# Norm, stack transfers, masked product and weight split of an eight-core attention chain

## The chip, the cores and the metric

One Trainium2 chip, all eight cores; each core computes one batch element, and the cores exchange nothing. The metric is the device time in microseconds of the slowest core. All values are fp32.

## The reference, cut to what it computes

Four stages in a row on x (8, 256, 512) with a context c (8, 256, 512):

```python
# L0: attention over conv1x1 projections, 16 heads of 16, 512 positions
x = Wo @ attn(Wq @ x, Wk @ c, Wv @ c) + bo + x
# L1: cross attention, 16 heads of 32, then an MLP (M1)
n = layer_norm(x, ln1_w, ln1_b)
x = x + attn(n @ q_w + q_b, c @ k_w + k_b, c @ v_w + v_b, key_mask) @ cproj_w + cproj_b
x = x + gelu(layer_norm(x, ln2_w, ln2_b) @ fc_w + fc_b) @ proj_w + proj_b
# L2: relative attention, 16 heads of 64, queries, keys and values from x and c, then a norm
# L3: self attention (L3S), cross attention (L3C), MLP (M3), 16 heads of 32, each after its own layer norm
scores = scores * mask - 10000.0 * (1.0 - mask)      # L3S and L3C only
probs  = softmax(scores)
```

## The kernel before, in words

Each engine walks one list of steps, `PLAN`, and does its own part of each step, so the order of the plan is the order of every engine's instructions. The stages are L0, L1, M1, L2, L3S, L3C and M3. A product of two fp32 operands is done as three TensorE products of their high and low parts (`product`, L407 to L411). Weights come in pieces of 1024 (some 512) columns per partition, one load of up to 512 KB each, into four raw slots, from the queue of SyncE (SP), which issues every DMA of the kernel. Pool makes the high part (L795) and the low part (L798) of a piece; for `DVE_PIECES` (12 to 33 and 72 to 87: the MLP weights and some of L2's) VectorE makes the high part instead (step `whigh`, L999), and Pool the low. `with_weights` (L304) puts the `load` of a piece before the step that uses the fifth piece before it, and `whigh` three pieces ahead. A load into a raw slot waits until the piece that held the slot has been split.

An attention stage of 32-wide heads (L1, L3S, L3C) runs 16 score units in two chunks of eight. A chunk's q or k comes out of PSUM, is split in high and low parts by ACT (L850) and VectorE (L1046) into `chunk_parts`, is spilled to a scratch tensor in DRAM (L728, two DMAs of 256 KB, one for each half of the chunk) and read back into `q_stack` or `k_stack` (L696) in the order in which the scores want it: for each half, four DMAs of 128 KB, one for each block of 32 partitions. q lays its parts out as high, high, low, low and k as high, low, high, low, so each part is read twice. SP issues a chunk's read when it comes to the next chunk's spill, or to the next `v` or score step. Unit 0 waits for the first half of chunk 0, unit 4 for its second, unit 8 and unit 12 for those of chunk 1. Some chunks don't go through DRAM but are laid out by TensorE with selection matrices: q0 of L1 and L3C, q0 and k0 of L3S. So k0, k1 and q1 of L1 and L3C and k1 and q1 of L3S go through DRAM. The chunk of a slot can be overwritten by ACT only when its spill has landed (L841 to L845).

The stages with context keys (L1, L3C) start by `from_context`: k of chunk 0, its part, v, the layer norm of the rows, then the turning of the normalised rows by TensorE transposes (L1279). The layer norm (`norm`) is bn_aggr on VectorE, Sqrt on ACT (L926, with a table load), reciprocal (L1021) and two row blocks of subtract and multiply (L1023) on VectorE. TensorE issues idle transposes ahead of and behind the turning (`keep_clock`, L1217: 18 ahead except in L3S, 16 behind).

The softmax of a masked unit in L3S and L3C is, on VectorE, score times scale times `mask_mul` from PSUM into `probs` in SBUF (L1097), then for each tile a masked maximum out of `probs` (L1100), which writes score plus mask back and a `neg_max`; ACT takes the exponent from `probs` (L880). L1 has no product, and its maximum reads the score bank in PSUM.

Of the kernel before, what the change touches and what calls it, by code (L numbers as in the profile page):

```python
# [48 lines left out]
PIECE = 1024  # L49
PROB_SLOTS = 5  # L50
# [138 lines left out]
def make_plan():  # L189
# [4 lines left out]
    def from_context(st):  # L194

        return ([("k", st, 0), ("ktake", st, 0), ("v", st, 0), ("norm", st, 0), ("vtake", st, 0), ("kpart", st, 0)]
                + prologue(st)[1:] + chunk("k", st, 1))
# [106 lines left out]
def with_weights():  # L304

    used_at = []
    for at, (kind, st, i) in enumerate(STEPS):
        index = [0, 1] if kind == "out" and not st.conv else [i]
        used_at += [at for j in index if (st.name, "o" if kind == "out" else kind, j) in PIECES]
    first = {}  # L310
    for n, ld, _, _ in PIECES.values():
        first.setdefault(ld, n)
    ahead = {}
    for ld, n in first.items():
        ahead.setdefault(used_at[max(0, n - LOAD_AHEAD)], []).append(("load", None, ld))
    for n in DVE_PIECES:
        ahead.setdefault(used_at[n - HIGH_AHEAD], []).append(("whigh", None, n))

    for at, (kind, st, _) in enumerate(STEPS):
        if kind == "csplit" and st is not L0:  # L320
            C_SPLITS[min(n for n, use in enumerate(used_at) if use > at) + SPLIT_SLOTS - 1] = st
    return [step for at, own in enumerate(STEPS) for step in ahead.get(at, []) + [own]]
# [42 lines left out]
SPILLS = [sum(key not in SPREAD for key in list(CHUNK)[_n % 2:_n + 1:2]) for _n in range(len(CHUNK))]  # L365
SECONDS = [sum(key[1] not in ("l0", "l2") and key not in SPREAD for key in list(CHUNK)[_n % 2:_n + 1:2])
# [35 lines left out]
def raw(ap):  # L402

    return ap.bitcast(F32)
# [9 lines left out]
def program(nc, t, out):  # L414
    with ExitStack() as ctx:
# [9 lines left out]
        def sem(name):  # L425
# [12 lines left out]
        stats, mean_var, rstd = sb("stats", [P, 2, 6]), sb("mean_var", [P, 2, 2]), sb("rstd", [P, 2])  # L438
        std, eps_col = sb("std", [P, 2]), sb("eps", [P, 1])
# [29 lines left out]
                                                   (P, 2, BANK) if name in ("l0", "l2") else (2, 2, P, ROWS), F32).ap()  # L469
# [13 lines left out]
        stacked_second = {(kind, s): sem(f"stacked_second_{kind}{s}") for kind in "qk" for s in range(2)}  # L483
        stats_ready, xn_ready, x_high, x_low = sem("stats_ready"), sem("xn_ready"), sem("x_high"), sem("x_low")
# [93 lines left out]
        def second_stack_count(which, st, c):  # L578

            late = 16 * 8 if which == "q" and c % 2 == 1 else 0  # L580
            upto = ATTENTIONS[:ATTENTIONS.index(st) + 1]
            return late + 16 * 4 * sum(s.head_dim == 32 and (which, s.name, c % 2) not in SPREAD for s in upto)
# [19 lines left out]
        def stack_count(which, st, c):  # L602

            total = 0
            for kind, s, i in PLAN:
                if kind == which and i % 2 == c % 2 and (kind, s.name, i) not in SPREAD:
                    total += 16 * {16: 8, 32: 4, 64: 2}[s.head_dim]
                    if s is st and i == c:
                        return total
            raise KeyError((which, st.name, c))  # L610
# [17 lines left out]
        with nc.Block() as block:  # L628
            @block.sync
            def _(sp):  # L630
# [27 lines left out]
                def stack(kind, st, c):  # L658
# [31 lines left out]
                    elif st.head_dim == 32:  # L690

                        for b in range(2):
                            if b == 1:
                                sp.wait_ge(spilled_second[n % 2], 16 * SECONDS[n])
                            for s in range(4):
                                sp.dma_start(dst[32 * s:32 * s + 32, b * 1024:(b + 1) * 1024].rearrange("r (j n) -> r j n", j=4),  # L696
                                             src[parts[s], b].rearrange("(j r) n -> r j n", r=32)
                                             ).then_inc(done if b == 0 else stacked_second[kind, c % 2], 16)
# [12 lines left out]
                for kind, st, i in PLAN:  # L711
# [4 lines left out]
                    if kind in ("qpart", "kpart"):  # L716
# [9 lines left out]
                        else:  # L726
                            for b, done in enumerate((spilled[n % 2], spilled_second[n % 2])):
                                sp.dma_start(dst[:, b].rearrange("s p n -> p s n"), src[:, :, b * ROWS:(b + 1) * ROWS]).then_inc(done, 16)  # L728
# [39 lines left out]
            def _(pool):  # L768
# [13 lines left out]
                for n, ld, at, cols in PIECES.values():  # L782
# [15 lines left out]
                    nc.gpsimd.tensor_tensor(low, src, raw(high), ALU.subtract).then_inc(w_ready, 1)  # L798

            @block.scalar  # L800
            def _(act):
                for kind, st, i in PLAN:
# [121 lines left out]
                    elif kind == "norm":  # L924
                        act.wait_ge(var_ready, norm_stages.index(st) + 1)
                        nc.scalar.activation(std[:, :], mean_var[:, :, 1], ACT.Sqrt, bias=eps_col[:, 0:1]).then_inc(std_ready, 1)  # L926

            @block.vector
            def _(dve):
# [42 lines left out]
                for kind, st, i in PLAN:  # L972
# [41 lines left out]
                    elif kind == "norm":  # L1014
# [7 lines left out]
                        for e in range(2):  # L1022
                            ins = nc.vector.tensor_scalar(xn[:, e, :], x[:, e, :], mean_var[:, e, 0:1], rstd[:, e:e + 1],  # L1023
                                                          ALU.subtract, ALU.mult)
                            ins.then_inc(xn_ready, 1)
# [57 lines left out]
                    elif kind == "soft":  # L1083
# [12 lines left out]
                        if st.mask == "score":  # L1096
                            linked(nc.vector.scalar_tensor_tensor(sm, s, st.scale, mask_mul[:, :, :], ALU.mult, ALU.mult))  # L1097
                        for e in range(st.unit_tiles):

                            ins = nc.vector.tensor_tensor_reduce(  # L1100
                                sm[:, e, :], s[:, e, :] if st.mask == "key" else sm[:, e, :],
# [95 lines left out]
            def _(pe):  # L1197
# [71 lines left out]
                for kind, st, i in PLAN:  # L1269
                    if kind == "turnx" and i == 0:  # L1270
                        banks = ps_xt
                        if st is not L3S:
                            keep_clock(IDLE_NORM)
                        for e in range(2):

                            pe.wait_ge(xn_ready, 2 * norm_stages.index(st) + e + 1)
# [5 lines left out]
                        keep_clock(IDLE_TURNED, ps_mix)  # L1282
# [345 lines left out]
```

## Time and profile before

| | |
|---|---|
| median of the runs shown | 655.69 us (649.1 and 662.28) |
| the profiled execution | 653.52 us |
| its span, slowest core (3) | 651.7 us |
| spans of the other cores | 639.0 to 647.6 us |
| mean granted clock | 0.939 to 0.951 |
| busy: TensorE, VectorE, ACT, Pool | 87%, 62%, 48%, 41% of the span |
| DMA | 84.00 MB, 129 GB/s over the span |

The times in a row are microseconds from the start of the span of core 3. Every view is of one execution; the last number of a plain timeline row is a count of like instructions, and the bracket behind it is the idle time of the engine just ahead and what ended it. The stages lie at about 0 to 112 (L0), 112 to 172 (L1), 172 to 233 (M1), 233 to 445 (L2), 445 to 520 (L3S), 520 to 590 (L3C) and 590 to 652 (M3).

### The profile page before, as it was taken

What the parts mean: (1) busy time and instruction counts of PE and PEld (TensorE: products, weight loads), DVE (VectorE), ACT (ScalarE), POOL (GpSimd) and SP (SyncE); (2) the same over time, 40 slices, a digit from 0 to 9 for tenths busy, and PEclk for the clock granted to TensorE, in tenths of its full rate; (3) what the DMA queues carried; (4) which work ended last, traced back from release to release, by engine and by line L of the source; (5) the groups of instructions that cost most, each with busy time, mean ns of one, the idle gap of its engine ahead of it and who ended that gap; (6) DMA issues with size and microseconds to landing.
All of it is one profiled execution on the core that took longest, in us unless ns stands there. A gap on an engine that the chain in (4) does not pass through costs nothing.

```text
span 651.7 us, 11517 instructions; the slowest of 8 cores (639.0 to 651.7 us)
## 1 busy us (share of the span) xinstructions
PE 566.9 (87%) x4170; PEld 454.7 (70%) x4170; DVE 401.6 (62%) x830; ACT 314.3 (48%) x794; POOL 268.3 (41%) x151
## 2 busy tenths in 40 slices
PE   1899999977789979999999997987976897778997
PEld 0666677964579969887886885657863586546996
DVE  4688885665566674546547445545579466976442
ACT  2598994465442214546436345423465433773221
POOL 5532001520347878564462462210626082103684
PEclk9999999987899979999999999897997699779999
DMA  8190500496036554968748749000481417802350
GB/s 230 58 206 18 131 1 3 102 252 181 2 96 181 174 181 130 263 173 215 196 131 217 193 140 240 10 2 1 140 218 48 146 59 213 214 2 65 112 180 32
DMA packets 37959, 84.00 MB, mean 129 GB/s; under 512 B 4240, under 2 KB 19216, under 8 KB 37904
## 3 DMA queue, kind: packets, MB, share of 16 engines
q1 hardware_dynamic: 37904, 83.28, 46.3%
q8 instruction: 34, 0.56, 0.4%
q14 instruction: 21, 0.17, 0.1%
HBM read 70.15 MB, written 13.11 MB: 128 GB/s over the span
## 4 chain that ended last, share of the span: by engine, by line
PE 66%; DVE 13%; DMA 8%; issue 6%; ACT 4%; SPq 2%; ACTq 0%; DVEq 0%
PE in L409 9%; PE in L410 9%; PE in L411 9%; PE turn L1413 7%; PE mix L1448 6%; PE score L1397 5%; PE in L1448 3%; PE score L1385 3%; DMA scratch_q_l<-chunk_parts 2%; DMA q_stack<-scratch_q_l 2%; DVE probs L1100 2%; PE score L409 2%; PE score L411 2%; PE score L410 2%; DVE probs L1097 2%
## 5 line engine op out<-in xcount | busy, mean ns | idle before, releaser
L798 POOL TENSOR_TENSOR w_low<-w_raw,w_high 128x1024 fp32r<-128x1024 f32 (+1 forms) x88 | 205.8, 2344 | 126.4 <-DVE w_high L999 122.2
L795 POOL TENSOR_SCALAR w_high<-w_raw 128x1024 fp32r<-128x1024 f32 (+1 forms) x50 | 50.9, 1017 | 237.9 <-PE in L411 159.8
L880 ACT ACTIVATE probs<-score,neg_max 128x512 f32<-128x512 f32 x128 | 88.9, 695 | 36.0 <-DVE neg_max L1088 35.0
L1413 PE MATMUL turn<-ident,probs 128*128 128x128 f32 x560 | 90.7, 288 | 9.0 <-ACT probs L880 8.5
L1413 PEld LDWEIGHTS turn<-ident,probs 128*128 128x128 f32 x560 | 72.0, 148 | 24.9 <-ACT probs L880 12.4
L1088 DVE TENSOR_REDUCE neg_max<-score 128x1 f32<-128x512 f32 x128 | 84.2, 681 | 4.5 <-PE score L1397 4.1
L890 ACT ACTIVATE turned<-turn 128x512 f32<-128x512 f32 x105 | 62.5, 595 | 45.5 <-PE turn L1413 45.4
L880 ACT ACTIVATE probs<-probs,neg_max 128x256 f32<-128x256 f32 x96 | 47.8, 499 | 33.2 <-DVE neg_max L1100 33.2
L1448 PE MATMUL mix<-turned,v 128*32 128x128 f32 (+2 forms) x608 | 58.3, 365 | 4.3 <-issue 2.2
L1397 PE MATMUL score<-k_stack,q_stack 128*128 128x512 f32 x128 | 45.3, 438 | 3.5 <-DMA q_stack<-scratch_q_l 3.5
L409 PE MATMUL in<-c_high,w_high 128*128 128x256 f32 (+1 forms) x100 | 30.8, 308 | 15.4 <-DVE c_low L1003 14.5
L850 ACT ACTIVATE chunk_parts<-in,cols 128x256 fp32r<-128x256 f32 (+1 forms) x32 | 15.6, 524 | 58.5 <-PE in L411 39.1
L999 DVE CAST w_high<-w_raw 128x1024 fp32r<-128x1024 f32 x38 | 41.4, 1116 | 3.5 <-DMA w_raw<-in_weights 3.5
L409 PE MATMUL in<-x_high,w_high 128*128 128x256 f32 (+1 forms) x132 | 39.5, 300 | 3.3 <-DVE x_low L1008 3.3
L1391 PE MATMUL score<-k_stack,q_stack 128*128 128x256 f32 x96 | 25.0, 349 | 19.1 <-DVE neg_max L1100 6.6
L1046 DVE SCALAR_TENSOR_TENSOR chunk_parts<-in,cols,chunk_parts 128x256 fp32r<-128x256 f32 (+1 forms) x32 | 16.5, 545 | 36.4 <-ACT chunk_parts L850 36.4
L410 PE MATMUL in<-x_low,w_high 128*128 128x256 f32 (+1 forms) x132 | 38.8, 294 | 0.0
L411 PE MATMUL in<-x_high,w_low 128*128 128x256 f32 (+1 forms) x132 | 38.8, 294 | 0.0
L1110 DVE COPY turned<-turn 128x512 f32<-128x512 f32 x35 | 24.1, 690 | 23.4 <-PE turn L1413 23.0
L1448 PEld LDWEIGHTS mix<-turned,v 128*32 128x32 f32 (+1 forms) x608 | 23.5, 124 | 21.3 <-issue 15.5
L1385 PE MATMUL score<-k_stack,q_stack 128*128 128x512 f32 x64 | 31.1, 488 | 3.7 <-ACT probs L880 2.4
L1391 PEld LDWEIGHTS score<-k_stack,q_stack 128*128 128x128 f32 x96 | 16.1, 211 | 25.9 <-issue 9.8
(182 smaller groups left out, 1423.3 us busy)
## 6 DMA issues: line engine op xcount, KB each, us to landing
w_raw<-in_weights SPq DMA_DIRECT2D x83, 512.0 KB, 6.6
k_stack<-scratch_k_l SPq DMA_DIRECT2D x14, 512.0 KB, 7.4
scratch_k_l<-chunk_parts SPq DMA_DIRECT2D x8, 512.0 KB, 3.9
scratch_q_l<-chunk_parts SPq DMA_DIRECT2D x8, 512.0 KB, 3.7
q_stack<-scratch_q_l SPq DMA_DIRECT2D x14, 256.0 KB, 7.4
k_stack<-scratch_k_l SPq DMA_DIRECT2D x24, 128.0 KB, 5.8
k_stack<-scratch_k_l3c SPq DMA_DIRECT2D x16, 128.0 KB, 6.4
bias_row<-in_bias_rows SPq DMA_DIRECT2D x5, 256.0 KB, 7.5
```

The source lines that it names most:

```text
L409: nc.tensor.matmul(out, lhs[0], rhs[0], start=start, stop=False)
L410: nc.tensor.matmul(out, lhs[0], rhs[1], start=False, stop=False)
L411: return nc.tensor.matmul(out, lhs[1], rhs[0], start=False, stop=stop)
L795: nc.gpsimd.tensor_scalar(high, src, 1.0, 1.0, ALU.mult, ALU.mult).then_inc(w_high, 1)
L798: nc.gpsimd.tensor_tensor(low, src, raw(high), ALU.subtract).then_inc(w_ready, 1)
L880: ins = nc.scalar.activation(probs[:, u % PROB_SLOTS, e * st.keys:(e + 1) * st.keys], src[:, e * st.keys:(e + 1) * st.keys], ACT.Exp, scal ...
L890: nc.scalar.activation(turned[:, u % TURNED_SLOTS, :], turn_bank(st, i)[:, :], ACT.Copy).then_inc(kept_act, 1)
L1088: nc.vector.tensor_reduce(neg_max[:, u % MAX_SLOTS, 0:st.unit_tiles], s, AX.X, ALU.max, negate=True).then_inc(maxed, 1)
L1385: ins = nc.tensor.matmul(bank[:, :], q_stack[:, h % 2, a + tile * P:a + (tile + 1) * P], ks[:, a:a + COLS], start=True, stop=True)
L1397: ins = nc.tensor.matmul(bank[:, :], qs[:, b:b + P], ks[:, a:a + COLS], start=e == 0, stop=e == 1)
L1413: ins = nc.tensor.transpose(turn_bank(st, i)[:, a:a + P], probs[:, u % PROB_SLOTS, b:b + P], ident[:, :])
L1448: ins = nc.tensor.matmul(dst, v_sb[:, a:a + st.wide], moving, start=(part == 0 and j == 0), stop=(part == st.per_tile - 1 and j == st.key_ ...
```

## The change

- In `from_context` the order becomes k, v, norm, ktake, kpart, vtake, which puts Sqrt ahead of ktake and vtake on ACT.
- `with_weights` gets `late()`: in L1, L3S and L3C a load whose place lies between the first q step and score unit 4 goes to just before score unit 4, and a `whigh` so placed before unit 10 goes there. That moves three loads of L1 and one whigh, five loads of L3S, and three loads and one whigh of L3C.
- The scratch tensors of 32-wide heads are laid out (2, 2, 32, 4, 256). A chunk's spill becomes four DMAs of 128 KB in place of two of 256 KB, a half of k one read of 512 KB and a half of q two of 256 KB in place of four of 128 KB each; every read repeats its source by an added front dimension of step 0 and count 2.
- Pool's low part is made in instructions of 256 columns: four for a piece of 1024.
- The score times mask product is written in place in PSUM, and the masked maximum reads it there.
- Row block 1 of the norm goes to ACT (scale rstd, bias -mean * rstd, which VectorE makes in a new instruction of one column); block 0 stays on VectorE.
- The 18 idle transposes ahead of the turning stay in the MLPs alone; the 16 behind it go in L1 and L3C.

```diff
@@ make_plan @@
-        return ([("k", st, 0), ("ktake", st, 0), ("v", st, 0), ("norm", st, 0), ("vtake", st, 0), ("kpart", st, 0)]
+        return ([("k", st, 0), ("v", st, 0), ("norm", st, 0), ("ktake", st, 0), ("kpart", st, 0), ("vtake", st, 0)]
@@ with_weights @@
+    def late(at, unit):
+
+        for st in (L1, L3S, L3C):
+            end = STEPS.index(("score", st, unit))
+            if STEPS.index(("q", st, 0)) <= at < end:
+                return end
+        return at
+
-        ahead.setdefault(used_at[max(0, n - LOAD_AHEAD)], []).append(("load", None, ld))
+        ahead.setdefault(late(used_at[max(0, n - LOAD_AHEAD)], 4), []).append(("load", None, ld))
-        ahead.setdefault(used_at[n - HIGH_AHEAD], []).append(("whigh", None, n))
+        ahead.setdefault(late(used_at[n - HIGH_AHEAD], 10), []).append(("whigh", None, n))
@@ SP, stack reads @@
-                            for s in range(4):
-                                sp.dma_start(dst[32 * s:32 * s + 32, b * 1024:(b + 1) * 1024].rearrange("r (j n) -> r j n", j=4),
-                                             src[parts[s], b].rearrange("(j r) n -> r j n", r=32)
-                                             ).then_inc(done if b == 0 else stacked_second[kind, c % 2], 16)
+                            end, at = done if b == 0 else stacked_second[kind, c % 2], slice(b * 1024, (b + 1) * 1024)
+                            if kind == "k":
+                                sp.dma_start(dst[:, at], src[b].rearrange("s r j n -> (s r) (j n)").unsqueeze(0).to_broadcast([2, 64, 1024])
+                                             ).then_inc(end, 16)
+                            else:
+                                for s in range(2):
+                                    sp.dma_start(dst[64 * s:64 * s + 64, at], src[b, s].rearrange("r j n -> r (j n)").unsqueeze(0)
+                                                 .to_broadcast([2, 32, 1024])).then_inc(end, 16)
@@ SP, spill @@
-                                sp.dma_start(dst[:, b].rearrange("s p n -> p s n"), src[:, :, b * ROWS:(b + 1) * ROWS]).then_inc(done, 16)
+                                for s in range(2):
+                                    sp.dma_start(dst[b, s].rearrange("r j n -> j r n"), src[:, s, b * ROWS:(b + 1) * ROWS]
+                                                 ).then_inc(done, 16)
@@ Pool @@
-                    nc.gpsimd.tensor_tensor(low, src, raw(high), ALU.subtract).then_inc(w_ready, 1)
+                    for part in range(0, cols, LOW_PIECE):
+                        at_part = slice(part, part + LOW_PIECE)
+                        ins = nc.gpsimd.tensor_tensor(low[:, at_part], src[:, at_part], raw(high)[:, at_part], ALU.subtract)
+                    ins.then_inc(w_ready, 1)
@@ ACT, norm @@
+                        act.wait_ge(shift_ready, norm_stages.index(st) + 1)
+                        nc.scalar.activation(xn[:, 1, :], stage_x(st)[:, 1, :], ACT.Identity, bias=neg_mean[:, 0:1],
+                                             scale=rstd[:, 1:2]).then_inc(xn_act, 1)
@@ VectorE, norm @@
-                        for e in range(2):
-                            ins = nc.vector.tensor_scalar(xn[:, e, :], x[:, e, :], mean_var[:, e, 0:1], rstd[:, e:e + 1],
-                                                          ALU.subtract, ALU.mult)
-                            ins.then_inc(xn_ready, 1)
+                        nc.vector.scalar_tensor_tensor(neg_mean[:, 0:1], mean_var[:, 1, 0:1], -1.0, rstd[:, 1:2], ALU.mult, ALU.mult
+                                                       ).then_inc(shift_ready, 1)
+                        nc.vector.tensor_scalar(xn[:, 0, :], x[:, 0, :], mean_var[:, 0, 0:1], rstd[:, 0:1],
+                                                ALU.subtract, ALU.mult).then_inc(xn_ready, 1)
@@ VectorE, soft @@
-                            linked(nc.vector.scalar_tensor_tensor(sm, s, st.scale, mask_mul[:, :, :], ALU.mult, ALU.mult))
+                            linked(nc.vector.scalar_tensor_tensor(s, s, st.scale, mask_mul[:, :, :], ALU.mult, ALU.mult))
-                                sm[:, e, :], s[:, e, :] if st.mask == "key" else sm[:, e, :],
+                                sm[:, e, :], s[:, e, :],
@@ PE, turnx @@
-                        if st is not L3S:
+                        if isinstance(st, Mlp):
                             keep_clock(IDLE_NORM)
-                            pe.wait_ge(xn_ready, 2 * norm_stages.index(st) + e + 1)
+                            pe.wait_ge(xn_act if e else xn_ready, norm_stages.index(st) + 1)
-                        keep_clock(IDLE_TURNED, ps_mix)
+                        if st not in (L1, L3C):
+                            keep_clock(IDLE_TURNED, ps_mix)
```

## Rows read from the trace of the kernel before

**Rows 1.** The page: busy time of each engine, share of the span, instructions.
```profile
PE 566.9 (87%) x4170; PEld 454.7 (70%) x4170; DVE 401.6 (62%) x830; ACT 314.3 (48%) x794; POOL 268.3 (41%) x151
```

**Rows 2.** The page: the chain that ended last, shares by engine.
```profile
PE 66%; DVE 13%; DMA 8%; issue 6%; ACT 4%; SPq 2%; ACTq 0%; DVEq 0%
```

**Rows 3.** Stretches: busy PE, PEld, DVE, ACT, POOL; PEclk, DMA share, GB/s.
```profile
134.00:152.00 18.00, 11.48 (x70) 9.88 (x74) 10.70 (x46) 11.12 (x37) 2.37 (x1) 0.81 1.00 247
...
188.00:232.00 44.00, 44.00 (x283) 40.09 (x282) 28.55 (x26) 12.34 (x32) 34.97 (x14) 1.00 0.62 185
...
512.00:520.00 8.00, 6.91 (x38) 4.57 (x37) 2.36 (x6) 1.44 (x3) 0.00 (x0) 0.67 0.78 295
...
548.00:564.00 16.00, 10.11 (x62) 9.14 (x62) 12.88 (x38) 8.33 (x29) 2.36 (x1) 0.82 0.98 243
```

**Rows 4.** Timeline of PE in L1: units 0, 8 and 10.
```profile
134.04 0.47 PE L1391 MATMUL score<-k_stack,q_stack 128*128 128x256 f32 x2 [1.57 <-DMA k_stack<-scratch_k_l]
...
150.35 0.80 PE L1391 MATMUL score<-k_stack,q_stack 128*128 128x256 f32 x2 [4.87 <-DMA q_stack<-scratch_q_l]
...
155.72 0.48 PE L1391 MATMUL score<-k_stack,q_stack 128*128 128x256 f32 x2
```

**Rows 5.** Timeline of PE in L3C: units 0, 8 and 10.
```profile
550.21 0.95 PE L1391 MATMUL score<-k_stack,q_stack 128*128 128x256 f32 x6 [3.57 <-DMA k_stack<-scratch_k_l3c]
...
563.58 0.80 PE L1391 MATMUL score<-k_stack,q_stack 128*128 128x256 f32 x2 [1.13 <-DMA q_stack<-scratch_q_l3c]
...
568.84 0.48 PE L1391 MATMUL score<-k_stack,q_stack 128*128 128x256 f32 x2
```

**Rows 6.** The chain in order of time, L0 to L1: start, us, what.
```profile
114.87 1.28 ACT L926
...
116.70 3.01 DVE xn L1023 x2
...
120.41 1.75 PE mix L1220 x16
...
135.02 8.49 DMA scratch_q_l<-chunk_parts
...
144.90 5.41 DMA q_stack<-scratch_q_l
```

**Rows 7.** Timeline of DVE in L3S: maximum (unit 11), product (unit 12).
```profile
498.57 2.19 DVE L1100 CUSTOM_DVE_ANT_0 probs<-probs,mask_add 128x256 f32<-128x256 f32 x1
...
501.04 0.68 DVE L1097 SCALAR_TENSOR_TENSOR probs<-score,mask_mul 128x512 f32<-128x512 f32 x1
```

**Rows 8.** Line of the masked maximum: min/median/max ns, first, last start.
```profile
L1100 DVE CUSTOM_DVE_ANT_0 probs<-probs,mask_add x64: 414/424/2546, 468.8 to 580.6; 128x256 f32<-128x256 f32 x64
...
L1100 DVE CUSTOM_DVE_ANT_0 probs<-score,mask_add x32: 411/418/425, 135.2 to 165.5; 128x256 f32<-128x256 f32 x32
```

**Rows 9.** Timeline of the SP queue in L1: start, us of issue, line, count.
```profile
127.16 1.04 SPq L728 DMA_DIRECT2D scratch_k_l<-chunk_parts  x2
...
128.30 3.80 SPq L696 DMA_DIRECT2D k_stack<-scratch_k_l  x8
```

**Rows 10.** Pool's groups by form: busy us, mean ns, idle before.
```profile
L798 POOL TENSOR_TENSOR w_low<-w_raw,w_high 128x1024 fp32r<-128x1024 f32 x80 | 195.2, 2446 | 125.7 <-DVE w_high L999 122.2
...
L798 POOL TENSOR_TENSOR w_low<-w_raw,w_high 128x512 fp32r<-128x512 f32 x8 | 10.6, 1320 | 0.7
```

**Rows 11.** Timeline of DVE in M1 and at the start of L2.
```profile
222.86 0.69 DVE L1193 TENSOR_TENSOR k_stack<-score,q_stack 128x512 fp32r<-128x512 f32 x1 [1.79 <-ACT score L914]
...
228.48 0.69 DVE L1193 TENSOR_TENSOR k_stack<-turn,q_stack 128x512 fp32r<-128x512 f32 x1 [1.64 <-ACT turn L914]
...
233.91 4.24 DVE L1008 TENSOR_TENSOR x_low<-x_odd,x_high 128x512 fp32r<-128x512 f32 x2
```

**Rows 12.** Timeline of the SP queue in L3C: the spill of k1.
```profile
540.19 0.87 SPq L728 DMA_DIRECT2D scratch_k_l3c<-chunk_parts  x2
```

**Rows 13.** Timeline of the SP queue in L3S: the spill of k1.
```profile
466.97 0.89 SPq L728 DMA_DIRECT2D scratch_k_l3s<-chunk_parts  x2
```

More of the change, by code:

```diff
@@ L49 @@
 PIECE = 1024
+LOW_PIECE = 256
 PROB_SLOTS = 5
@@ L363 @@
 CHUNK = {(kind, st.name, i): n for n, (kind, st, i) in enumerate(s for s in PLAN if s[0] in ("q", "k"))}
-SPILLS = [sum(key not in SPREAD for key in list(CHUNK)[_n % 2:_n + 1:2]) for _n in range(len(CHUNK))]
-SECONDS = [sum(key[1] not in ("l0", "l2") and key not in SPREAD for key in list(CHUNK)[_n % 2:_n + 1:2])
+SPILLS = [sum((1 if key[1] in ("l0", "l2") else 2) * (key not in SPREAD) for key in list(CHUNK)[_n % 2:_n + 1:2]) for _n in range(len(CHUNK))]
+SECONDS = [sum(2 * (key[1] not in ("l0", "l2") and key not in SPREAD) for key in list(CHUNK)[_n % 2:_n + 1:2])
            for _n in range(len(CHUNK))]
@@ L438, in program @@
         stats, mean_var, rstd = sb("stats", [P, 2, 6]), sb("mean_var", [P, 2, 2]), sb("rstd", [P, 2])
+        neg_mean = sb("neg_mean", [P, 1])
         std, eps_col = sb("std", [P, 2]), sb("eps", [P, 1])
@@ L468, in program @@
         scratch = {(kind, name, i): nc.dram_tensor(f"scratch_{kind}_{name}_{i}",
-                                                   (P, 2, BANK) if name in ("l0", "l2") else (2, 2, P, ROWS), F32).ap()
+                                                   (P, 2, BANK) if name in ("l0", "l2") else (2, 2, 32, 4, ROWS), F32).ap()
                    for kind, name, i in CHUNK}
@@ L483, in program @@
         stacked_second = {(kind, s): sem(f"stacked_second_{kind}{s}") for kind in "qk" for s in range(2)}
+        xn_act, shift_ready = sem("xn_ready_act"), sem("shift_ready")
         stats_ready, xn_ready, x_high, x_low = sem("stats_ready"), sem("xn_ready"), sem("x_high"), sem("x_low")
@@ L581, in second_stack_count @@
             upto = ATTENTIONS[:ATTENTIONS.index(st) + 1]
-            return late + 16 * 4 * sum(s.head_dim == 32 and (which, s.name, c % 2) not in SPREAD for s in upto)
+            return late + 16 * (2 if which == "q" else 1) * sum(s.head_dim == 32 and (which, s.name, c % 2) not in SPREAD for s in upto)
         def spread_banks(st):
@@ L606, in stack_count @@
                 if kind == which and i % 2 == c % 2 and (kind, s.name, i) not in SPREAD:
-                    total += 16 * {16: 8, 32: 4, 64: 2}[s.head_dim]
+                    total += 16 * {16: 8, 32: 2 if which == "q" else 1, 64: 2}[s.head_dim]
                     if s is st and i == c:
```

## The prediction

> **What bounds the kernel now.** I read the page first: busy time by engine [rows 1] and the chain that ended last [rows 2]. TensorE is busy for 87% of the span and holds 66% of the chain, so what is not TensorE's work is worth at most about a third of the span, and it has to be found by stage. The table by stretches [rows 3] does that. In the MLP M1 (188 to 232) TensorE is busy without a gap. In the starts of the two cross attentions L1 (134 to 152) and L3C (548 to 564) it is busy for 11.5 of 18 and 10.1 of 16 us, while all 16 DMA engines are busy: 7 and 6 us are lost there. The timeline of TensorE says to whom: score 0 of L1 comes 1.57 us late for k_stack and unit 8 4.87 us late for q_stack [rows 4]; in L3C 3.57 and 1.13 us [rows 5]. The chain in order of time [rows 6] gives the cause behind unit 8: q1's spill takes 8.49 us to land, then its stack read 5.41. Ahead of it stand the norm (table load 1.28, two row blocks 3.01) and 16 idle transposes (1.75). In L3S the wait is another: VectorE's masked maximum, 0.42 us when undisturbed, takes up to 2.5 us beside Pool [rows 7, 8].
>
> **The change, part by part, if a DMA keeps all 16 engines.**
> Norm and idle transposes (L1, L3C). With the Sqrt ahead of ktake, its table load and std are over some 2 us before 116.70, where VectorE's row blocks begin now and V's last matmul ends [rows 6]; VectorE's block 0 and ACT's block 1 then lie beside v, and no transposes fill. What is left is 1.1 us of turning: k1 starts at about 117.8 instead of 121.9, where the 16 idle transposes end (120.41 + 1.75, less the overlap of the pipeline), -4.1. In L3C likewise, -5. In M1 one block of 1.78 us goes to ACT at 0.63: -0.8; L3S and M3 -0.25 each.
> Loads moved behind score 4, wide spills and stacks. L1: scores start at about 129 instead of 134.0, the q1 spill no longer queues behind two weight loads and a 256 KB row, and unit 8 starts by 140.5 instead of 150.35: -10 in all, the norm's 4.1 included. L3C: unit 8 at about 552 instead of 563.6: -11.5 in all. Issue on SP costs about 0.48 us an instruction (3.80 / 8) [rows 9]: per chunk two more for the spill, six (k) or four (q) fewer for the reads.
> Product in PSUM. The masked maximum whose source is SBUF has a longest of 2546 ns against a median of 424, the one that reads PSUM 425 against 418 [rows 8]. Six such stalls in L3S between 468 and 501 (the last stands in [rows 7], 2.19 us) sum to 8.7 us; I take 6.5, as small copies from SBUF still meet Pool.
> Pool in quarters. A 1024-column subtract is 2.45 us, a 512-column one 1.32 [rows 10], so 2.2 ns a column and about 0.2 fixed; undisturbed pieces (2.35 and 1.23 from start to start) give 0.67 for 256 columns and +0.3 us a piece. In M1 TensorE takes a pair each 5.62 us (228.48 - 222.86) [rows 11]; Pool's pair would be 2 x 2.66 plus two casts that slip between the quarters (1.1) = 6.4. Over some six pairs, after the slack in the first is used: +3.2 (0 to +7: 0 if the casts cost nothing, 7 if VectorE's casts return only after a quarter each time). The same in M3 +1.2. What VectorE gets: x_low at L2's start (4.24 us for two that take 1.4 [rows 11]): -2.2.
> Sum: -10 - 0.8 + 3.2 - 2.2 - 0.25 - 6.5 - 11.5 - 0.25 + 1.2 = -27.
>
> Where the trace shows nothing: what the new access patterns do to the DMA engines. Every transfer of the kernel before has an outermost count of 16, 32, 64 or 128, and the stretches of [rows 3] show that one queue's transfers keep 16 engines busy. The new reads carry the repeat in front: the k read is (2, 64, 1024), the q reads (2, 32, 1024), outermost 2; the spills' destination is (4, 32, 256), outermost 4. How a transfer is dealt out to the engines is seen in no row. The bounds are: by its bytes or by all its rows, then all 16 engines still work, as above; or by its outermost count, then a read has two engines and a spill four. The nearest rows can't part the two, as all counts there are multiples of 16. I take the second as likelier: cutting the outermost dimension needs no knowledge of the inner ones. That tips the scale only a little, and the chance below says so.
> The Trainium skill states such a rule ("DMA: Bandwidth & Descriptors", section "Why a DMA increments its semaphore by 16 and not by 1"): the number of engines is the largest up to 16 that divides the slowest dimension of both patterns, and its "Rules for kernel authors" name a leading zero-stride repeat as a case. By it the reads have two engines and the spills four; no row here shows it. The Trainium skill ("GPSIMD Engine Reference", section 3.1) puts two software dispatches on each Pool instruction against VectorE's one of 156 ns; at that, quarters would cost 0.47 us a piece instead of 0.3, and M1 about 2 us more.
>
> **The sum if the outermost count sets the engines.** 512 to 520 is a stretch of weight loads with 4 KB rows: 295 GB/s at a share of 0.78, so 23.6 GB/s an engine [rows 3]. Each half of k (one read of 0.524 MB written) and of q (two reads, on the same two engines) then takes 0.524 MB / 47.2 GB/s = 11.1 us; a chunk's spill on four engines 5.6 us. All begin at the same engines, so they queue.
> L1: k0, k1 and q1 go through DRAM. k1's spill is issued at 127.2 - 4.1 = 123.1 [rows 9], with its four issues and 5.6 us done at 130.0; k0's read lies behind it. Six halves and q1's spill follow: 6 x 11.1 + 5.6 = 72.2, the last lands at 202.2. The weight loads now stand behind score 4, so behind these reads; the first lands at about 204.5, and VectorE's cast of piece 12 blocks it ahead of unit 10. Unit 10 started at 155.72 [rows 4]: +49.
> L3C: the same with k1's spill at 540.2 - 5.0 [rows 12]: 542.1 + 72.2 = 614.3, load 616.6, unit 10 was at 568.84 [rows 5]: +48.
> L3S: k1 and q1. Spill at 467.0 [rows 13], done 473.9, then 22.2 + 5.6 + 22.2 = 523.9; unit 12 (second halves of chunk 1) reached VectorE at 501.04 [rows 7], +23, less 1 for stalls behind it: +22.
> Elsewhere the sum above without L1, L3S, L3C: +1. Together +120, and 653.5 + 120 = 774 against the profiled execution, whose span is 651.7; the median shown is 655.7, 2 us above it, which I leave out. The rate is read where 12 engines a core shared the memory; two a core can only be faster. An eighth faster takes 11% of the 212 us of such queueing (77.8 + 77.8 + 56), -24: 750. I take the middle, rounded down: **760 us**.
> Bounds: spills free as well (-16) and a little overlap: 725. Spills with their 1 KB rows at the 15.4 GB/s an engine of the stretch 134 to 152 (247 / 16) cost 8.5 us instead of 5.6: +15, and Pool's upper bound +7: 796, so 800.
>
> **Rivals.**
> 1. Faster: transfers keep 16 engines. Speaks for it: every stretch with DMA work shows the load spread evenly. Speaks against it: no pattern like the new ones among them. 653.5 - 27 = 626 (612 to 640). It decides from the point at which a half lands in under about 5 us; from 7 us on the wide reads lose against what they replace. 0.36, of which a small part is the form in which the wide reads land no sooner than the narrow ones: L1 and L3C then keep little more than the norm's 4 and 5 us and the loads' turn, 636.
> 2. No change: 16 engines, but Pool's quarters cost much more than 0.3 us, say 1.2 a piece. M1's 12 pieces give +14 and M3's 12 +11 in place of +3 and +1; 626 + 21 = 647. Against it: 1024 and 512 columns lie on one line with little fixed cost [rows 10]. 0.05.
> 3. Few engines, as forecast: 0.59.
>
> **How the numbers follow.** The likeliest case gives 760, its own range is 725 to 800. To hold 8 in 10, the range reaches over both signs: 618 to 790 (left out: the tails of both). A measurement of this kernel can tell some 2% (13 us) from no change. Faster by over 2%: rival 1, 0.36. Within 2%: 0.05. Slower: 0.59.
>
> **What would show it.** In the profile after, the page's DMA line: if reads have two engines, the stretches of L1 (130 to 200) show a DMA share near 0.1 and some 50 GB/s, with TensorE idle behind k_stack and q_stack, and a k_stack read of 512 KB takes over 11 us to land (22 and more when queued); with 16 engines it lands in about 6. A granted clock that falls after such idle time adds to it. Norm: the table load ahead of the first ktake, k1 right behind the turning. Product: no masked maximum over 0.5 us. Pool: pieces of 2.7 us, pairs in M1 each 6.4. The forecast is wrong outright if the reads use all 16; it is too high if the reads of k and q lie on different engines, since then their queues halve, and L1 and L3C cost some 25 us each.

## The result, and the profile after

The changed kernel takes 767.75 us at the median of 11 runs, the kernel before 648.11 us of 10: ratio 1.185, 95% interval 1.182 to 1.188, so 18.5% slower. The profiled execution has spans of 758.8 to 764.3 us. The forecast was 760 us. Some runs of most kernels, and one die of some profiles, ran at a lower clock than the rest; the ratios leave those runs out and the medians do not, so a median can stand some us above what its ratio says.

The page of the changed kernel, busy time by engine and shares of the chain that ended last; they answer to [rows 1] and [rows 2]:

```profile
PE 558.4 (73%) x4102; PEld 446.8 (58%) x4102; DVE 375.5 (49%) x830; ACT 320.0 (42%) x799; POOL 313.9 (41%) x399
...
PE 46%; DMA 18%; SPq 13%; POOL 7%; DVE 7%; issue 5%; ACT 3%; POOLq 0%; ACTq 0%; DVEq 0%
```

TensorE does the same work (68 idle transposes fewer); its share of the chain falls by 20 points, while DMA gains 10 and the SP queue 11. Who waits, in the view of TensorE's waits (total, times, longest, us):

```profile
PE score L1416 <- DMA q_stack<-scratch_q_l: 39.8, 2, 34.3
PE score L1416 <- DMA q_stack<-scratch_q_l3c: 38.2, 2, 33.7
PE score L1416 <- DMA q_stack<-scratch_q_l3s: 37.2, 2, 30.6
...
PE score L1416 <- DMA k_stack<-scratch_k_l: 13.2, 1, 13.2
PE score L1416 <- DMA k_stack<-scratch_k_l3c: 13.1, 1, 13.1
```

Eight waits sum to 141.5 us, all for stack reads. The stretches in which little else happens show the cause (columns as in [rows 3]; the last three are the granted clock, the DMA share and GB/s):

```profile
156.00:180.00 24.00, 0.00 (x0) 0.00 (x0) 0.06 (x2) 1.22 (x6) 0.00 (x0) 0.50 0.13 52
...
632.00:654.00 22.00, 0.00 (x0) 0.00 (x0) 3.02 (x11) 2.93 (x11) 0.00 (x0) 0.54 0.13 52
```

A DMA share of 0.13 is two engines of sixteen (0.125), at 52 GB/s together, 26 each; in [rows 3] the same kind of stretch had a share of 1.00 and 247 GB/s. The spills show their count too. In L3S the four DMAs of k1's spill are issued from 505.86 to 508.3 and its read only at 511.01, so in between nothing but the spill is on its way:

```profile
508.00:511.00 3.00, 3.00 (x29) 3.00 (x27) 2.93 (x13) 2.19 (x8) 0.00 (x0) 1.00 0.27 89
```

Four engines of sixteen are 0.25. The granted clock stands at 0.50, the 1.2 GHz level of the two, while TensorE does nothing, and the first units behind the wait run at it: the two score products of unit 8 take 0.79 us. The timeline of TensorE in L1, units 0, 8, 12, answering to [rows 4], and in L3C, to [rows 5]:

```profile
140.68 1.62 PE L1416 MATMUL score<-k_stack,q_stack 128*128 128x256 f32 x6 [13.19 <-DMA k_stack<-scratch_k_l]
...
188.15 0.79 PE L1416 MATMUL score<-k_stack,q_stack 128*128 128x256 f32 x2 [34.27 <-DMA q_stack<-scratch_q_l]
...
200.69 0.79 PE L1416 MATMUL score<-k_stack,q_stack 128*128 128x256 f32 x2 [5.54 <-DMA q_stack<-scratch_q_l]
...
617.47 1.62 PE L1416 MATMUL score<-k_stack,q_stack 128*128 128x256 f32 x6 [13.08 <-DMA k_stack<-scratch_k_l3c]
...
665.46 0.80 PE L1416 MATMUL score<-k_stack,q_stack 128*128 128x256 f32 x2 [33.70 <-DMA q_stack<-scratch_q_l3c]
...
677.26 0.80 PE L1416 MATMUL score<-k_stack,q_stack 128*128 128x256 f32 x2 [4.54 <-DMA q_stack<-scratch_q_l3c]
```

The timeline of the SP queue in L1, which answers to [rows 9]:

```profile
120.79 2.68 SPq L745 DMA_DIRECT2D scratch_k_l<-chunk_parts  x4
123.57 4.25 SPq L709 DMA_DIRECT2D k_stack<-scratch_k_l  x2
127.86 8.57 SPq L660 DMA_DIRECT2D bias_row<-in_bias_rows  x1
136.48 12.89 SPq L745 DMA_DIRECT2D scratch_q_l<-chunk_parts  x4
149.48 4.50 SPq L709 DMA_DIRECT2D k_stack<-scratch_k_l  x2
154.08 24.98 SPq L713 DMA_DIRECT2D q_stack<-scratch_q_l  x4
...
184.08 23.27 SPq L651 DMA_DIRECT2D w_raw<-in_weights  x5
```

Eight reads took 3.80 us to issue before [rows 9]; now one bias row takes 8.57 and four reads 24.98. So the queue moves on only slowly while two engines work off what they hold, and the weight loads that were moved behind score 4 are not issued before 184.

**Where the time went.** The marks are bn_aggr of a stage's norm, and for L2 its first x_low; a stage is counted from its mark to the next one, L0 from the start. For core 1 of both kernels (the slowest core of the changed one; the kernel before took 640.5 us on it), the timeline of VectorE before,

```profile
110.28 0.25 DVE L1018 BATCH_NORM_AGGREGATE mean_var<-stats 128x2 f32<-128x6 f32 x2
...
178.84 0.25 DVE L1018 BATCH_NORM_AGGREGATE mean_var<-stats 128x2 f32<-128x6 f32 x2
...
231.75 4.24 DVE L1008 TENSOR_TENSOR x_low<-x_odd,x_high 128x512 fp32r<-128x512 f32 x2
...
439.85 0.25 DVE L1018 BATCH_NORM_AGGREGATE mean_var<-stats 128x2 f32<-128x6 f32 x2
...
515.11 0.25 DVE L1018 BATCH_NORM_AGGREGATE mean_var<-stats 128x2 f32<-128x6 f32 x2
...
585.88 0.25 DVE L1018 BATCH_NORM_AGGREGATE mean_var<-stats 128x2 f32<-128x6 f32 x2
```

and after:

```profile
111.13 0.25 DVE L1042 BATCH_NORM_AGGREGATE mean_var<-stats 128x2 f32<-128x6 f32 x2
...
227.59 0.25 DVE L1042 BATCH_NORM_AGGREGATE mean_var<-stats 128x2 f32<-128x6 f32 x2
...
283.05 2.34 DVE L1032 TENSOR_TENSOR x_low<-x_odd,x_high 128x512 fp32r<-128x512 f32 x2
...
488.40 0.25 DVE L1042 BATCH_NORM_AGGREGATE mean_var<-stats 128x2 f32<-128x6 f32 x2
...
587.56 0.25 DVE L1042 BATCH_NORM_AGGREGATE mean_var<-stats 128x2 f32<-128x6 f32 x2
...
707.19 0.25 DVE L1042 BATCH_NORM_AGGREGATE mean_var<-stats 128x2 f32<-128x6 f32 x2
```

Differences of neighbouring marks, with the forecast of each and, in the last columns, two kernels of the experiments on their core 1:

| stage | before | after | difference | forecast | b1_all16 | c1_old_transfers |
|---|---|---|---|---|---|---|
| L0 | 110.3 | 111.1 | +0.9 | 0 | 110.4 | 110.8 |
| L1 | 68.6 | 116.5 | +47.9 | +49 | 63.3 | 59.3 |
| M1 | 52.9 | 55.5 | +2.6 | +2.4 | 55.5 | 55.6 |
| L2 | 208.1 | 205.4 | -2.8 | -2.2 | 202.2 | 202.3 |
| L3S | 75.3 | 99.2 | +23.9 | +22 | 66.3 | 65.6 |
| L3C | 70.8 | 119.6 | +48.9 | +48 | 64.5 | 61.1 |
| M3 | 54.6 | 57.1 | +2.5 | +1 | 57.2 | 57.2 |
| span | 640.5 | 764.3 | +123.8 | +120 | 619.4 | 611.8 |

### The profile page after: what moved, and what is told of

It reads as the page before. It is cut to its first block, busy times and chain, and to the rows that moved or that the text cites. A ratio compares the mean times of both kernels' runs of the same rounds, so it can differ in the third digit from the quotient of the medians.

```text
span 764.3 us, 11608 instructions; the slowest of 8 cores (758.8 to 764.3 us)
## 1 busy us (share of the span) xinstructions
PE 558.4 (73%) x4102; PEld 446.8 (58%) x4102; DVE 375.5 (49%) x830; ACT 320.0 (42%) x799; POOL 313.9 (41%) x399
## 4 chain that ended last, share of the span: by engine, by line
PE 46%; DMA 18%; SPq 13%; POOL 7%; DVE 7%; issue 5%; ACT 3%; POOLq 0%; ACTq 0%; DVEq 0%
POOL w_low L818 7%; PE in L419 7%; DMA w_raw<-in_weights 6%; PE in L421 6%; SPq L713 6%; PE in L420 6%; PE turn L1438 6%; PE mix L1473 6%; PE score L1422 4%; SPq L745 4%; DMA q_stack<-scratch_q_l3s 3%; PE score L1410 3%; DMA k_stack<-scratch_k_l3c 2%; DMA scratch_q_l3s<-chunk_parts 2%; PE in L1473 2%
## 5 line engine op out<-in xcount | busy, mean ns | idle before, releaser
L818 POOL TENSOR_TENSOR w_low<-w_raw,w_high 128x256 fp32r<-128x256 f32 x336 | 252.2, 784 | 197.2 <-DVE w_high L1023 193.0
L1416 PE MATMUL score<-k_stack,q_stack 128*128 128x256 f32 x96 | 29.0, 401 | 151.3 <-DMA q_stack<-scratch_q_l 39.8
L1416 PEld LDWEIGHTS score<-k_stack,q_stack 128*128 128x128 f32 x96 | 19.6, 259 | 159.0 <-DMA q_stack<-scratch_q_l 40.3
L901 ACT ACTIVATE probs<-probs,neg_max 128x256 f32<-128x256 f32 x96 | 47.9, 500 | 55.2 <-DVE neg_max L1124 54.7
L1121 DVE SCALAR_TENSOR_TENSOR score<-score,mask_mul 128x512 f32<-128x512 f32 x32 | 22.2, 695 | 80.6 <-PE score L1416 80.6
L1124 DVE CUSTOM_DVE_ANT_0 probs<-score,mask_add 128x256 f32<-128x256 f32 x96 | 36.6, 421 | 44.4 <-PE score L1416 43.3
L1023 DVE CAST w_high<-w_raw 128x1024 fp32r<-128x1024 f32 x38 | 34.4, 917 | 25.8 <-DMA w_raw<-in_weights 25.7
L1422 PE MATMUL score<-k_stack,q_stack 128*128 128x512 f32 x128 | 44.3, 430 | 1.5 <-DMA q_stack<-scratch_q_l 1.5
```

Of the source, the lines that this page charges most:

```text
L818: ins = nc.gpsimd.tensor_tensor(low[:, at_part], src[:, at_part], raw(high)[:, at_part], ALU.subtract)
L901: ins = nc.scalar.activation(probs[:, u % PROB_SLOTS, e * st.keys:(e + 1) * st.keys], src[:, e * st.keys:(e + 1) * st.keys], ACT.Exp, scal ...
L1416: ins = nc.tensor.matmul(bank[:, e * ROWS:(e + 1) * ROWS], qs[:, b:b + P], ks[:, a:a + ROWS], start=True, stop=True)
L1422: ins = nc.tensor.matmul(bank[:, :], qs[:, b:b + P], ks[:, a:a + COLS], start=e == 0, stop=e == 1)
```

## The experiments

Twelve kernels in three groups; each group ran on one chip beside the kernel before.

**Is it the number of engines, and of which transfers?** In `a1_reads16` the reads alone have their rows outermost:

```diff
-  k: dst[:, at] <- src[b] "(s r) (j n)", unsqueeze(0).to_broadcast([2, 64, 1024])
+  k: for e in range(2): dst[64*e:64*e+64, at] <- src[b] as (64, 1024)
-  q: for s in range(2): dst[64*s:64*s+64, at] <- src[b, s], to_broadcast([2, 32, 1024])
+  q: for s in range(4): dst[32*s:32*s+32, at] <- src[b, s // 2] as (32, 1024)
```

> The changed kernel with its stack reads alone recast: a half of k is two DMAs of 64 rows and a half of q four of 32 rows, each with its rows (64, 32) outermost and no repeat; descriptors stay 4 KB and the spills keep their outermost count of 4. Theory A (a transfer gets only as many DMA engines as its outermost count allows): the six 11 us halves of L1 and L3C shrink to about 3 us each, what stays is three spills a stage on four engines, 5.6 us instead of 2.5. 626 for all 16 engines plus about 3 us in each of L1, L3S and L3C: 635 (625 to 645). Theory B (late loads and orders, not the reads, cost the time): still over 740. Theory C (the 4 KB rows or the new scratch layout are slow in themselves): over 700, with k_stack and q_stack waits as in the changed kernel.

Measured: 653.73 us (649.6 and 657.9), above the 625 to 645 expected; in its profile six cores have spans of 636.3 to 639.0 us, against 758.8 to 764.3 (cores 4 and 5, at a granted clock of 0.91, 646.3 and 647.8). So some 125 us of a core's span go with the outermost dimension of the reads. Theories B and C fall: the late loads and the 4 KB rows are still there. Set beside `b1_all16` below, which differs in the spills alone, core 1 takes 3.4, 5.9 and 6.6 us more in L1, L3S and L3C; 3 each had been expected.

`a2_spills16` recasts the spills alone, four DMAs of 64 KB a half with 32 rows outermost:

```diff
-  for s in range(2): dst[b, s] "r j n -> j r n" <- src[:, s, b]           # outermost 4
+  for j in range(4): dst[b, :, :, j] "s r n -> r s n" <- src[32*j:32*j+32, :, b]   # outermost 32
```

> The changed kernel with its spills alone recast: each half is four DMAs of 64 KB, one for each 32 partitions, 32 rows outermost; the reads keep their repeat in front. Theory A: reads stay on two engines, so nearly all of the loss stays; the spills' share of those two engines falls from 5.6 to about 2 us, two of them in each chain of L1 and L3C and in L3S: 767 - 20 = 747 (735 to 760). Theory C (layout): no more than 10 us from the changed kernel. If the spills were the main cost: under 700.

Measured: 752.65 us, 15 below the changed kernel, inside 735 to 760. The spills on four engines are a small part of the loss, some 15 us here and, in those three stages of a1, 16.

**Is it the count or the repeat?** A repeat of step 0 and an outermost count of 2 come together in the change. `a3_q16_k_repeat` takes q out (its reads as in a1) and leaves k with the repeat; `a4_q16_k_dim2` reads the same bytes of k without any repeat, but with two parts in front:

```diff
-  scratch (2, 2, 32, 4, ROWS);  dst[:, at] <- src[b], to_broadcast([2, 64, 1024])
+  scratch (2, 2, 33, 4, ROWS);  for e in range(2): dst[64*e:64*e+64, at] <- src[b, :, 0:32] as (2, 32, 1024)
```

> The changed kernel with q's reads alone recast (four of 32 rows, rows outermost, no repeat); k keeps its one read with the repeat in front, (2, 64, 1024). Theory A: q's two halves no longer queue 22.2 us on two engines in L1, L3S and L3C, about 3 us stay: 767 - 3 x 19 = 710 (695 to 725). Unit 8 of L1 then waits for k_stack, not q_stack. Theory B: no change from 767.

> As the run before in this list, but k is read without any repeat: two DMAs of 64 rows a half, whose source is (2, 32, 1024) because the two parts of k lie one padding row apart in the scratch tensor, so the outermost count is 2 and no step is 0. Theory A (the count is what matters): as the run with the repeat, 710, within 6 us. Theory D (the repeated source, step 0, is what is slow): as with all reads on 16 engines, 635.

Measured: 729.77 us (728.1 and 731.5) and 739.89 us (four runs, 732.1, 733.6, 746.2 and 781.8). Both profiles show unit 8 of L1 on core 2 at the same moment (the norm's mark lies at 110.84 and 109.80); first a3, then a4:

```profile
184.13 0.79 PE L1416 MATMUL score<-k_stack,q_stack 128*128 128x256 f32 x2 [28.36 <-DMA q_stack<-scratch_q_l]
```

```profile
184.12 0.79 PE L1417 MATMUL score<-k_stack,q_stack 128*128 128x256 f32 x2 [29.79 <-DMA q_stack<-scratch_q_l]
```

So the repeat is not what is slow: with a count of 2 in front and no step of 0 the read is as slow. Theory D falls. That the read has two engines then is seen in a4 itself, on core 2, where k0's four DMAs have been issued at 122.47 to 127.90:

```profile
130.00:134.00 4.00, 0.00 (x0) 0.00 (x0) 2.07 (x4) 2.57 (x4) 0.00 (x0) 0.50 0.13 52
```

The size was missed: I had 710 for both. L1, L3S and L3C are 12 to 16 us shorter in a3 than in the changed kernel (core 2 and core 1), where I had 19 each. Unit 8 of L1 comes only 4 us earlier (184.13 against 188.15), though q's first half no longer takes 10 us on two engines. VectorE's cast of piece 12, for which the changed kernel waits until 203.22, comes in a3 at

```profile
189.69 0.69 DVE L1023 CAST w_high<-w_raw 128x1024 fp32r<-128x1024 f32 x1
```

and without a wait, so 13.5 us earlier. So the gain lies behind unit 8, with q's second half and the loads, and I had counted both halves in full. What holds q's first half in a3 is not shown; its weight loads are issued at 169.12 in place of 184.08, and the DMA share is 0.83 from 172 to 180, while unit 8 still waits. I had also forecast that unit 8 would name k_stack; it names q_stack, since q's reads stand behind k's in one queue.

**What are the other parts worth once all transfers have 16 engines?** `b1_all16` is a1 and a2 together. The next three undo one part each on top of it.

> The changed kernel with reads and spills recast so that every transfer has at least 32 rows outermost; all else as changed. Theory A (engine count is the whole of the loss): the sum of the forecast's other case, 653.5 - 27 = 626, now against the median of about 648 of the kernel before: 621 to 635, ratio 0.96 to 0.98. If other parts of the change cost time too (Pool in quarters, loads too late): ratio 0.99 or more.

Measured: 630.83 us, ratio to the kernel before 0.975 (0.973 to 0.977), inside the expected 0.96 to 0.98, but short of the 0.966 of the sum (626 / 648; with the 27 us taken from 648 it would be 0.958).

`b2_all16_pool1024`:

```diff
-LOW_PIECE = 256
+LOW_PIECE = 1024
```

> As all16, with Pool's low part in one instruction again. If the quarters cost what M1 and M3 of the changed kernel show (each 2.5 us longer) and give 2 us back at L2's start: 3 us faster than all16. If the shorter instructions are worth more, since VectorE slips in between: 3 us slower.

Measured: 629.12 us, ratio 0.972 (0.969 to 0.976), an interval that overlaps b1's: neither the 3 us faster nor the 3 us slower shows. The profile says why. The start of L2 in b2, then in b1 (timelines of VectorE, core 1):

```profile
224.30 4.18 DVE L1033 TENSOR_TENSOR x_low<-x_odd,x_high 128x512 fp32r<-128x512 f32 x2
```

```profile
229.28 1.86 DVE L1033 TENSOR_TENSOR x_low<-x_odd,x_high 128x512 fp32r<-128x512 f32 x2
```

Quarters make M1 3.4 us longer (55.5 from mark to mark against 224.30 - 172.22 = 52.1, the same sum for b2) and M3 2.6. They take 5.2 from L2 (207.4 in b2, 202.2 in b1), 2.3 of them from these two instructions, and 1.9 from L3S and L3C together.

`b3_all16_nolate` puts loads and casts back at their old places (`late` returns its argument).

> As all16, with the weight loads and the two casts back at their old places. If the later place is what frees the q1 read: q1's stack lands some 4 us later in L1 and L3C, 6 to 9 us slower than all16. If the reads land in time anyway: within 2 us.

Measured: 635.96 us, ratio 0.984 (0.981 to 0.987): 5.1 us more than b1, below the 6 to 9 expected. Unit 8 of L1 on core 1, b3 then b1:

```profile
146.64 0.80 PE L1417 MATMUL score<-k_stack,q_stack 128*128 128x256 f32 x2 [5.72 <-DMA q_stack<-scratch_q_l]
```

```profile
142.90 0.80 PE L1417 MATMUL score<-k_stack,q_stack 128*128 128x256 f32 x2 [2.07 <-DMA q_stack<-scratch_q_l]
```

The later place is worth 3.7 us there, 3.0 over L1 as a whole.

`b4_all16_nopsum`:

```diff
-  scalar_tensor_tensor(s, s, st.scale, mask_mul ...);   maximum reads s
+  scalar_tensor_tensor(sm, s, st.scale, mask_mul ...);  maximum reads sm (SBUF)
```

> As all16, with the product written to SBUF again and the masked maximum reading it there. If the six stalls of L3S (8.7 us in the kernel before) are what it takes away: 6 us slower than all16. If Pool's quarters have already cut a stall from 2.5 to under 1 us: 1 to 3 us slower. No masked maximum over 1 us in the second case.

Measured: 632.93 us, ratio 0.977 (0.974 to 0.980): 2 us above b1, with intervals that overlap. The masked maximum's line in b4, which answers to [rows 8]:

```profile
L1125 DVE CUSTOM_DVE_ANT_0 probs<-probs,mask_add x64: 417/424/1246, 455.3 to 559.7; 128x256 f32<-128x256 f32 x64
```

The longest is 1246 ns where it was 2546, with Pool's instructions at a mean of 784 ns in place of 2446. In b2, where Pool has its long instructions and the product is in PSUM, the longest is 426. So the product in PSUM takes the stall away by itself, and quarters alone only shorten it. No run here leaves out both, so how far their worths add up was not measured. (I had set under 1 us as the sign of this; it is 1.2.)

**The parts without the wide transfers, and the wide transfers alone.** `c1_old_transfers` is the changed kernel with the scratch layout, spills and reads of the kernel before:

> The changed kernel with scratch layout, spills and stack reads of the kernel before (1 KB rows, 32 or 128 rows outermost, two spills and four reads a half); all other parts stay. If the wide layout is worth something once it has 16 engines: 4 to 8 us slower than all16 (630.8 there), so 635 to 639. If the gain of all16 comes from the other parts alone: 631, within 2 us.

Measured: 626.02 us, ratio 0.960 (0.955 to 0.966), the fastest kernel of the study, and against the expectation: not slower than b1 but 1.5% faster, by the two ratios. Unit 0 of L1 on core 5, b1 then c1:

```profile
131.62 1.62 PE L1417 MATMUL score<-k_stack,q_stack 128*128 128x256 f32 x6 [4.62 <-DMA k_stack<-scratch_k_l]
```

```profile
127.46 0.95 PE L1410 MATMUL score<-k_stack,q_stack 128*128 128x256 f32 x6 [1.62 <-DMA k_stack<-scratch_k_l]
```

and the SP queue ahead of it, b1 then c1:

```profile
121.13 5.17 SPq L746 DMA_DIRECT2D scratch_k_l<-chunk_parts  x8
126.40 2.37 SPq L710 DMA_DIRECT2D k_stack<-scratch_k_l  x4
```

```profile
119.97 0.87 SPq L740 DMA_DIRECT2D scratch_k_l<-chunk_parts  x2
120.94 5.04 SPq L708 DMA_DIRECT2D k_stack<-scratch_k_l  x8
```

The layout with 4 KB rows asks for eight spill instructions where 16 engines are to be kept; they take 5.17 us of SP in place of 0.87, and k's first read is issued 5.5 us later (1.2 of it the core's own later mark). What its longer rows save in the read is less. A layout with 4 KB rows and fewer spill instructions was not tried.

`c3_before_wide16` and `c2_before_wide2` put the new scratch layout and its transfers alone into the kernel before, once with the transfers of b1, once with those of the change:

> The kernel before with the new layout and the transfers of all16 alone (4 KB rows, at least 32 rows outermost). If 4 KB rows shorten the reads behind units 0 and 8 of L1 and L3C: 4 to 8 us faster than the kernel before, 638 to 642. If the reads wait for the spills and their number rather than for bytes: within 2 us of 646.

> The kernel before with the changed transfers and scratch layout alone (reads with the repeat in front, spills four in front). If the transfers are the whole loss whatever stands around them: +115 to +125 on the kernel before, 762 to 772. If the later place of the loads, behind the reads, makes part of it: +95 or less, 742 or below, since here the loads lie ahead of the reads.

Measured: c3 654.46 us, ratio 1.005 (1.002 to 1.009), so 3 us slower, where 4 to 8 us faster or no change was expected. c2 782.99 us (776.8 and 789.2), above the 762 to 772 expected. Its waits for q_stack are 35.3 us in L3C, 35.2 in L3S, and in L1

```profile
PE score L1412 <- DMA q_stack<-scratch_q_l: 38.3, 2, 34.0
```

They are those of the changed kernel within 3 us each, with the loads at their old places. So the transfers alone cost more than the whole change: core 1 spans 774.0 us in c2, 133.5 above the kernel before, against 123.8 in the changed kernel. The rest of the change is worth 28.7 us on core 1 when it stands alone (640.5 - 611.8 in c1) and only 9.7 (774.0 - 764.3) beside the two-engine reads; a gain that lies ahead of such a wait only makes the wait longer.

`c4_all16_norm_old` is b1 with the norm as before:

```diff
-  k, v, norm, ktake, kpart, vtake; row block 1 on ACT; idle transposes in the MLPs
+  k, ktake, v, norm, vtake, kpart; both row blocks on VectorE; 18 and 16 idle transposes
```

> As all16, with the norm as before: order of the context stages, both row blocks on VectorE, 18 and 16 idle transposes. If k1's start, 4 us earlier in L1 and 5 in L3C, reaches unit 8: 8 to 10 us slower than all16, 639 to 641. If the DMA chain absorbs it, or the lower clock without the idle transposes gives it back: within 3 us.

Measured: 639.48 us, ratio 0.988 (0.984 to 0.992): 1.3% above b1 by the two ratios, 8 us, as the first theory said: the gain is neither absorbed by the DMA chain nor given back by a lower clock. This is the worth of order, block on ACT and idle transposes together; they were not run apart.

## Why the prediction was right, point by point

**The two cases and the choice.** The likeliest case came in, at 767.75 against 760, inside its own range of 725 to 800 and with the mechanism that it named: two engines for a read. What decided between the cases was an argument without a row: how a transfer is dealt out. The Trainium skill ("DMA: Bandwidth & Descriptors", "Why a DMA increments its semaphore by 16 and not by 1") gives the largest count up to 16 that divides both slowest dimensions. The trace agrees for the reads, with a share of 0.13 (2 of 16), for the spills, with 0.27 (4 of 16 are 0.25), and, in a4, for a count of 2 without a repeat.

**Rate.** 23.6 GB/s an engine was taken from a stretch of [rows 3] and an eighth more allowed; the stretch 156 to 180 gives 26, 10% more, so a half takes 0.524 MB / 52 GB/s = 10.1 us, not 11.1.

**The chain of halves in L1.** Forecast, in core 3's times with the norm's mark at 112.61: unit 0 at 130.0 + 11.1 = 141, q1's last half at 202.2, first load at 204.5, so 28.5, 89.6 and 91.9 us behind the mark. The trace, with its mark at 111.13, has unit 0 at 140.68 (29.6), unit 12 at 200.69 (89.6), and VectorE's cast of piece 12, which was to block unit 10, at 203.22 (92.1):

```profile
203.22 0.69 DVE L1023 CAST w_high<-w_raw 128x1024 fp32r<-128x1024 f32 x1 [9.42 <-DMA w_raw<-in_weights]
```

VectorE takes the maxima of unit 10 at 204.27, right behind the cast, as forecast. That the times fit so well is in part luck. The engines were faster, some 6 us over these halves, and something that the sum did not have made up for it. The two engines were never idle, as the share is at least 0.13 in every 3 us from 123 to 204; but they carry their part of the loads with 16 engines too, and from 186 to 195, ahead of q's last half, the share is 0.86 and more. Whether that is the whole of it is not shown. In L3S the forecast had unit 12 75.3 us behind the norm's mark (523.9 - 448.6); it is 76.0 (564.42 - 488.40).

**From the sum to 760.** The sum at the rate of the rows was +120; the medians differ by 119.6, core 1 by 123.8. From this sum 14 us were taken off for a faster rate, which leaves +106.5 on 653.5. That step went the wrong way: the rate was faster, and the time was not. It hardly shows in the final figure, as the base of 653.5 lay 5 us above the 648.11 of the ten runs: 760 is 8 us low, the difference 13.

**Norm.** k1 was to start 4.1 us earlier. From the mark to k1 it was 121.91 - 112.61 = 9.3 us; it is 115.84 - 111.13 = 4.7:

```profile
111.41 0.30 ACT L947 ACTIVATE std<-mean_var,eps 128x2 f32<-128x2 f32 x1 [3.94 <-DVE mean_var L1042]
...
112.36 0.82 ACT L949 ACTIVATE xn<-x_odd,neg_mean,rstd 128x512 f32<-128x512 f32 x1 [0.65 <-DVE neg_mean L1046]
```

```profile
115.05 1.03 PE L1303 MATMUL score<-ident,xn 128*128 128x128 f32 x8
115.84 0.37 PE L419 MATMUL in<-c_high,w_high 128*128 128x256 f32 x1
```

The Sqrt comes right behind the mark, with no table load between (it is over by then, at 106.19 for 1.28 us), and the turning follows v without a gap.

**Product in PSUM.** The line after, answering to [rows 8], with no stall left in 96:

```profile
L1124 DVE CUSTOM_DVE_ANT_0 probs<-score,mask_add x96: 411/421/425, 141.5 to 690.7; 128x256 f32<-128x256 f32 x96
```

Its worth, 6.5 us, was forecast as if it stood alone; next to quarters b4 measures 2 us, 3.7 of L3S on core 1.

**Pool.** Forecast: pairs of 6.4 us in M1. The timeline of Pool there:

```profile
243.64 55.49 POOL L818 TENSOR_TENSOR w_low<-w_raw,w_high 128x256 fp32r<-128x256 f32 x68 [0.70 <-DVE w_high L1023]
```

68 quarters, 17 pieces, without a pause: 3.26 us a piece, 6.5 a pair. Pool is the bound there now, TensorE's 5.62 us a pair are not; on the page Pool's low parts hold 7% of the chain. M1 came out +2.6 for +2.4 forecast. M3 was mis-sized, +1 for a measured +2.5. The price of a quartered piece was too low as well: four quarters with VectorE idle, next to one instruction at the same place before (189.56 2.40), are

```profile
240.11 2.83 POOL L818 TENSOR_TENSOR w_low<-w_raw,w_high 128x256 fp32r<-128x256 f32 x4 [0.90 <-DVE w_high L1023]
```

so +0.43 us where I had 0.3. The estimate from the Trainium skill ("GPSIMD Engine Reference", section 3.1), 0.47, was the nearer one; it counts the 156 ns that the section gives for a VectorE dispatch once for each of the three added instructions. The 2 us more that it would have put on M1 did not show (+2.6 against +2.4).

**The other case, -27.** It never came in as such: b1, its nearest kernel, has -2.5%, some 16 us of the 648. The step that failed in it is the worth of wide spills and reads. It had them as part of -10 in L1 and -11.5 in L3C; measured, b1 has -5.2 and -6.3 there, and c1, without the wide transfers, -9.3 and -9.7. In total c1's core 1 is 28.7 us faster than before, near the 27 of the sum, but by errors that cancel: L2 -5.8 for a forecast -2.2 and L3S -9.7 for -6.8, against M3 +2.6 for +1 and some 2 us too little in L3C.

## What to carry to other kernels

Before a DMA is widened, read its two access patterns as the instruction will carry them, and look at the count in front: here a count of 2, repeat or not, left a transfer two engines and a count of 4 four, and the later transfers of the queue waited behind it. A copy to two places is better written as two DMAs with rows in front. In the profile the sign is a DMA share of n/16 in a stretch where engines wait for a DMA, and issue times on the queue's engine that grow from tenths to whole microseconds. And test the parts of a change apart: here all parts but one together make the kernel 4% faster, and the one turned that into 18.5% slower.

## What was not expected

- **The queue's engine stands still.** SP needs 0.48 us for a read before; in the changed kernel four reads take 24.98 us and one bias row, which goes out to 128 partitions, 8.57. So the weight loads come late in issue, and not in data alone.
- **Fewer instructions in a step are not fewer on the path.** With 16 engines the wide layout halves k's read instructions, keeps q's and makes eight spills of two; c3 and c1 show 0.5% and 1.5% for it, on the wrong side.
- **One stall, one cure too many.** Pool in quarters cuts the longest masked maximum from 2546 to 1246 ns without the product in PSUM. The product in PSUM cuts it to 426 without quarters, and with both it is 425. Beside it the quarters do nothing for this stall; they cost time in M1 and M3, and what they give back lies mainly in L2.
